# Graph network of eight layers on one core: the first graph layer sums normalised rows before W, and the bit logic runs in products of 128 rows

### What does this kernel compute?

```python
def _L0_gnn_ref(input_features, adj, W, b):
    A = (adj != 0).astype(input_features.dtype)
    hidden = input_features @ W + b
    deg = jnp.sum(A, axis=0)
    return A @ hidden / deg[:, None]

# _L0_ffn: bit logic on every node
a_lo = _decode_nibble(x_bd, ALU_LO)           # argmax of 16 flags x > 0.5; also a_hi, b_lo, b_hi
# two rows (lo, hi) of features: two nibbles and three op flags, the rest zero
y_and = _mlp2(x_ge, and_w1, and_b1, and_w2, and_b2)   # relu(x w1 + b1) w2 + b2, 160 wide; also or, xor
sel = jnp.where(is_and[..., None, None], y_and, jnp.where(is_or[..., None, None], y_or, y_xor))
res_lo = jnp.clip(jnp.round(sel[..., 0, RESULT]), 0, 15).astype(jnp.int32)   # also res_hi
add_lo = 2.0 * jax.nn.one_hot(res_lo, 16, dtype=x_bd.dtype) * amask
out = x_bd.at[..., OUTPUT_LO:OUTPUT_LO + 16].add(add_lo)                     # also add_hi
```

### Which lines change?

The host also passes the transposed adjacency and one packed array of bit logic weights. The first graph layer gets functions of its own: an edge tile (f32r, 128 source rows by 1354 columns) is the moving operand, the two halves of the normalised rows are stationary, and six PSUM banks collect the sum, transposed, over 11 source tiles. The degree is accumulated by the operation that makes the edges. W is applied to the sum afterwards; the bias is folded into W by way of its column sums, with normalised rows that carry an added 1 (`norm`, `shift_weights`). The transposed adjacency has five buffers instead of three. Statistics of x wait for the padding only, and the square root's table is loaded ahead. In the bit logic the features of a row are split into a high and a low part, 128 rows in all with zeros, and meet one weight array of 484 columns in two f32r products per tile with five banks; ReLU moves into VectorE's multiply-and-sum, ScalarE copies the second layer's part, and GpSimd's addition waits for the features.

```diff
-        def turned_edges(n_):
-            return psum[:, turn_bank("L0_gnn", n_), 0:BANK // 2].bitcast(BF16)
-
...
-                    if x == "L0_gnn":
-                        pe.matmul(o, l[0], rr[0], start=st, stop=False)
-                        ins = pe.matmul(o, l[0], rr[1], start=False, stop=sp)
-                    else:
-                        ins = product(pe, o, l, rr, st, sp)
...
-                if x == "L0_gnn":
-                    v.wait_ge(s.adj_loaded[r % NADJ], b["adj_loaded"][r % NADJ] + 16 * (r // NADJ + 1))
-                    v.tensor_scalar(edges[:, r % NPROB, 0:N], ad, 0.0, None, ALU.not_equal).then_inc(s.probs_ready, 1)
-                    return
...
-                if x == "L0_gnn":
-
-                    rows = LAST if r == TILES - 1 else P
-                    v.tensor_reduce(deg_part[:, r, a_:a_ + w_],
-                                    turned_edges(n_)[:, 0:w_ * P].rearrange("p (b n) -> p b n", n=P)[:, :, 0:rows],
...
-            if x == "L0_gnn":
-                v.wait_ge(s.pt_ready, b["pt_ready"] + TILES * NG)
-                vstep(v, v.tensor_reduce(deg[:], deg_part[:, :, 0:TILES].rearrange("p r b -> p b r"), AX.X, ALU.add))
-
-                vstep(v, v.scalar_tensor_tensor(deg[:], valid[:], -1.0, deg[:], ALU.mult, ALU.add))
-                vstep(v, v.tensor_scalar(deg[:], deg[:], 1.0, None, ALU.add))
-                vstep(v, v.reciprocal(row_scale[:], deg[:]))
-                v.wait_ge(s.mixed_taken, b["mixed_taken"] + TILES)
-                for t in range(TILES):
-                    ins = v.scalar_tensor_tensor(resid[:, t, :], unscaled[:, t, :], row_scale[:, t:t + 1],
-                                                 resid[:, t, :], ALU.mult, ALU.add)
-                vstep(v, ins)
-                for t in range(TILES):
-                    row_stats(v, t)
 
...
+        def load_first_weights(q):
+            q.dma_start(zw_raw[:], d["L0_gnn_W"].rearrange("(k p) n -> p k n", p=P)).then_inc(zs.w_loaded, 16)
+            q.dma_start(zb_row[:], d["L0_gnn_b"].rearrange("(o n) -> o n", o=1).to_broadcast([P, D])).then_inc(zs.w_loaded, 16)
+
+        def load_turned_adjacency(q):
+            for j in range(TILES):
+                if j >= NADJ_T:
+                    q.wait_ge(zs.edges_ready, j - NADJ_T + 1)
+                rows = LAST if j == TILES - 1 else P
+                q.dma_start(adj_t_rows[0:rows, j % NADJ_T, :], d["adj_t"][j * P:j * P + rows, :]).then_inc(
+                    zs.adj_loaded[j % NADJ_T], 16)
+
         def load_nibble_weights(q):
+            q.dma_start(nib_raw[:], d["nib"]).then_inc(ns.w_loaded, 16)
+
+        FIRST_BANKS = (6, 7, 0, 1)
+
+        def row_first(j):
+
+            return LAST if j == TILES - 1 else P
+
+        def first_tensor(pe):
+            s = zs
+            pe.wait_ge(s.w_loaded, 32)
+            for kb in range(KD):
+                ins = pe.matmul(psum[:, 7, 0:D], ones[:], zw_raw[:, kb, :], start=kb == 0, stop=kb == KD - 1)
+            ins.then_inc(s.w_step, 1)
+            for j in range(TILES):
+                pe.wait_ge(s.edges_ready, j + 1)
+                pe.wait_ge(s.normed_hi, j + 1)
+                pe.wait_ge(s.normed_lo, j + 1)
+                for c, (at, width) in enumerate(CHUNKS):
+                    for kb in range(KD):
+                        for part, half in enumerate((normed_hi, normed_lo)):
+                            ins = pe.matmul(psum[:, 2 * c + kb, 0:width], half[:, j, kb * P:(kb + 1) * P],
+                                            edges[:, j, at:at + width], start=j == 0 and part == 0,
+                                            stop=j == TILES - 1 and part == 1)
+                        if j == TILES - 1:
+                            ins.then_inc(s.mixed, 1)
+            zt, w = pairs(z_hi, z_lo), pairs(zw_hi, zw_lo)
+            pe.wait_ge(s.w_step, W_STEPS["lo"])
+            for t in range(TILES):
+                rows = row_first(t)
+                pe.wait_ge(s.mixed_lo, 2 * (t // 4) + 2)
+                if t >= 4:
+                    pe.wait_ge(s.rows_used, t - 3)
+                o = psum[0:rows, FIRST_BANKS[t % 4], 0:D]
+                for kb in range(KD):
+                    ins = product(pe, o, zt(slice(None), kb, slice(t * P, t * P + rows)), w(slice(None), kb, slice(None)),
+                                  kb == 0, kb == KD - 1)
+                ins.then_inc(s.rows_ready, 1)
+
+        def first_scalar(a, rows_base):
+            s = zs
+            for j in range(TILES):
+                a.wait_ge(rows_normed, rows_base + j + 1)
+                a.copy(normed_hi[:, j, :], normed[:, j, :]).then_inc(s.normed_hi, 1)
+                if j == 5:
+                    a.wait_ge(s.w_step, W_STEPS["shifted"])
+                    a.copy(zw_hi[:], zw_raw[:]).then_inc(s.w_step, 1)
+            a.wait_ge(ns.w_loaded, 16)
+            a.copy(nib_hi[:], nib_raw[:]).then_inc(ns.w_split, 1)
+            for c, (at, width) in enumerate(CHUNKS):
+                for kb in range(KD):
+                    a.wait_ge(s.mixed, 2 * c + kb + 1)
+                    a.copy(z_hi[:, kb, at:at + width], psum[:, 2 * c + kb, 0:width]).then_inc(s.mixed_hi, 1)
+
+        def first_vector(v, rows_base):
+            s = zs
+
+            def norm(j):
+                v.tensor_scalar(normed[:, j, :], resid[:, j, :], rstd[:, j:j + 1], std[:, j:j + 1],
+                                ALU.mult, ALU.add).then_inc(rows_normed, 1)
+
+            def lo(j):
+                v.wait_ge(s.normed_hi, j + 1)
+                v.tensor_tensor(normed_lo[:, j, :], normed[:, j, :], normed_hi[:, j, :].bitcast(F32),
+                                ALU.subtract).then_inc(s.normed_lo, 1)
+
+            def edge(j):
+                v.wait_ge(s.adj_loaded[j % NADJ_T], 16 * (j // NADJ_T + 1))
+                v.tensor_scalar(edges[:, j, :], adj_t_rows[:, j % NADJ_T, :], 0.0, None, ALU.not_equal, ALU.add,
+                                accum_out=deg[:, j:j + 1]).then_inc(s.edges_ready, 1)
+
+            def shift_weights():
+                v.wait_ge(s.w_step, W_STEPS["summed"])
+                vstep(v, v.scalar_tensor_tensor(zb_row[:], psum[:, 7, 0:D], -1.0, zb_row[:], ALU.mult, ALU.add))
+                for kb in range(KD):
+                    ins = v.scalar_tensor_tensor(zw_raw[:, kb, :], zb_row[:], 1.0 / D, zw_raw[:, kb, :], ALU.mult, ALU.add)
+                ins.then_inc(s.w_step, 1)
+
+            vstep(v, v.engine_nop())
+            for t in range(TILES):
+                ins = v.bn_aggr(mean_var[:, t, :], stats[:, t, :])
+            vstep(v, ins)
+            v.tensor_scalar(var_eps[:], mean_var[:, :, 1], EPS, None, ALU.add).then_inc(var_ready, 1)
+            v.wait_ge(std_ready, 1)
+            vstep(v, v.reciprocal(rstd[:], std[:]))
+            vstep(v, v.tensor_tensor(var_eps[:], mean_var[:, :, 0], rstd[:], ALU.mult))
+            vstep(v, v.tensor_scalar(std[:], var_eps[:], -1.0, 1.0, ALU.mult, ALU.add))
+            v.wait_ge(valid_ready, 1)
+            vstep(v, v.tensor_tensor(std[:], std[:], valid[:], ALU.mult))
+            norm(0)
+            norm(1)
+            for j in range(TILES):
+                if j + 2 < TILES:
+                    norm(j + 2)
+                lo(j)
+                edge(j)
+                if j == 4:
+                    v.wait_ge(consts_ready, 1)
+                    shift_weights()
+                if j == 6:
+                    v.wait_ge(s.w_step, W_STEPS["hi"])
+                    v.tensor_tensor(zw_lo[:], zw_raw[:], zw_hi[:].bitcast(F32), ALU.subtract).then_inc(s.w_step, 1)
+
+            if moe_layers:
+                split_biases(v)
+            v.wait_ge(ns.w_split, 1)
+            v.tensor_tensor(nib_lo[:], nib_raw[:], nib_hi[:].bitcast(F32), ALU.subtract).then_inc(ns.w_split, 1)
+            v.wait_ge(s.edges_ready, TILES)
+            vstep(v, v.scalar_tensor_tensor(deg[:], valid[:], -1.0, deg[:], ALU.mult, ALU.add))
+            vstep(v, v.tensor_scalar(deg[:], deg[:], 1.0, None, ALU.add))
+            vstep(v, v.reciprocal(row_scale[:], deg[:]))
+            for c, (at, width) in enumerate(CHUNKS):
+                for kb in range(KD):
+                    v.wait_ge(s.mixed_hi, 2 * c + kb + 1)
+                    v.tensor_tensor(z_lo[:, kb, at:at + width], psum[:, 2 * c + kb, 0:width],
+                                    z_hi[:, kb, at:at + width].bitcast(F32), ALU.subtract).then_inc(s.mixed_lo, 1)
+            for t in range(TILES):
+                rows = row_first(t)
+                v.wait_ge(s.rows_ready, t + 1)
+                v.scalar_tensor_tensor(resid[0:rows, t, :], psum[0:rows, FIRST_BANKS[t % 4], 0:D],
+                                       row_scale[0:rows, t:t + 1], resid[0:rows, t, :], ALU.mult, ALU.add).then_inc(
+                    s.rows_used, 1)
+                if t >= 1:
+                    v.wait_ge(s.rows_used, t)
+                    row_stats(v, t - 1)
+            v.wait_ge(s.rows_used, TILES)
```

(166 more changed lines are left out.)

157 lines of the change are left out of this document (73 added, 84 removed).

### Where does the old version spend its time?

The page is one execution under the profiler, slowest core; times in us unless marked ns, Lnnn a source line. Parts: engine busy times, 40 slices in busy tenths (PEclk is TensorE's granted clock), DMA queues, the critical chain, the costliest instruction groups (busy, mean ns, idle before and its releaser), DMA issues.

```text
span 1378.9 us, 21125 instructions
## 1 busy us (share of the span) xinstructions
PE 1135.8 (82%) x6863; PEld 985.5 (71%) x6895; DVE 846.7 (61%) x1848; ACT 584.2 (42%) x963; POOL 297.4 (22%) x268
## 2 busy tenths in 40 slices
PE   3915999749999992588489999399989997778998
PEld 3913899738888882588467777288978996677886
DVE  6886556466666665798556666554555467564443
ACT  2402333326767662565155555243333343543110
POOL 3021233112323220000023332003320331251011
PEclk9965999759999996699589999699999998897999
DMA  3422271350101013450611111402210420231000
GB/s 118 154 95 80 75 271 53 104 200 31 38 30 38 30 31 118 168 219 13 227 35 46 42 46 42 137 32 81 69 60 21 189 72 14 84 98 47 24 28 31
DMA packets 56983, 113.46 MB, mean 82 GB/s; under 512 B 9269, under 2 KB 39815, under 8 KB 56141
## 3 DMA queue, kind: packets, MB, share of 16 engines
q1 hardware_dynamic: 46413, 89.84, 18.6%
q0 software_dynamic: 7648, 19.77, 4.6%
q10 hardware_dynamic: 2848, 2.88, 0.6%
HBM read 94.16 MB, written 18.29 MB: 82 GB/s over the span
## 4 chain that ended last, share of the span: by engine, by line
PE 64%; DVE 13%; issue 12%; DMA 5%; POOL 3%; ACT 2%; DVEq 0%; SPq 0%; POOLq 0%; ACTq 0%
PE psum L530 15%; PE psum L532 14%; PE psum L531 14%; PE psum L1376 7%; PE psum L656 3%; PE psum L1359 3%; DMA adj_rows<-in_adj 1%; PE psum L1352 1%; DVE pt_lo L928 1%; PE psum L575 1%; PE psum L1339 1%; DVE stats L537 1%; PE psum L1292 1%; DMA x_rows<-normed 1%; DVE probs L888 1%
## 5 line engine op out<-in xcount | busy, mean ns | idle before, releaser
L1590 DVE TENSOR_TENSOR w_up_lo<-expert_w,w_up_hi 128x1024 fp32r<-128x1024 f32 x116 | 142.0, 1226 | 83.1 <-ACT w_up_hi L1423 77.1
L775 ACT CAST pt_hi<-psum 128x512 fp32r<-128x512 f32 (+1 forms) x165 | 87.4, 552 | 220.7 <-PE psum L656 173.6
L928 DVE TENSOR_TENSOR pt_lo<-psum,pt_hi 128x512 fp32r<-128x512 f32 x132 | 81.0, 640 | 126.3 <-ACT pt_hi L775 126.2
L1022 POOL TENSOR_TENSOR probs<-probs,adj_rows 128x1354 f32<-128x1354 f32 x33 | 96.0, 2909 | 268.2 <-ACT probs L765 268.2
L530 PE MATMUL psum<-values_hi,pt_hi 128*128 128x256 f32 x484 | 141.9, 293 | 10.4 <-DVE pt_lo L928 10.4
L1423 ACT CAST w_up_hi<-expert_w 128x1024 fp32r x116 | 121.3, 1047 | 40.1 <-DVE target_row L1580 26.0
L532 PE MATMUL psum<-values_hi,pt_lo 128*128 128x256 f32 x484 | 137.7, 284 | 0.0
L531 PE MATMUL psum<-values_lo,pt_hi 128*128 128x256 f32 x484 | 137.2, 283 | 0.0
L1674 POOL DMA_INDIRECT y_rows<-slot_y,target_row x58 | 57.4, 990 | 271.1 <-DVE slot_y L1617 271.1
L575 PE MATMUL psum<-ident,normed 128*128 128x128 f32 x154 | 34.5, 393 | 98.8 <-DVE normed L553 75.3
L530 PE MATMUL psum<-w_up_hi,xt_hi 128*128 128x512 f32 x232 | 109.6, 473 | 1.6 <-issue 1.3
(11 more groups left out here) (395 smaller groups left out, 2972.9 us busy)
## 6 DMA issues: line engine op xcount, KB each, us to landing
adj_rows<-in_adj SPq DMA_DIRECT2D x50, 677.0 KB, 4.0
expert_w<-in_L_ffn_W SPq DMA_DIRECT2D x16, 1024.0 KB, 9.6
expert_w<-in_L_ffn_Wgu SPq DMA_DIRECT2D x8, 1024.0 KB, 8.1
gathered<-y_rows SPq DMA_DIRECT2D x8, 512.0 KB, 5.6
expert_w<-in_L_ffn_Wd SPq DMA_DIRECT2D x8, 512.0 KB, 11.5
routed_raw<-in_f_routed_out SPq DMA_DIRECT2D x4, 1024.0 KB, 9.3
x_rows<-normed ACTq DMA_DIRECT2D x2, 1408.0 KB, 12.4
in_raw<-in_f_in SPq DMA_DIRECT2D x2, 1024.0 KB, 8.5
```

What stands on the lines that cost most here:

```text
L775: a.copy(pt_hi[:, n_ % NPT, 0:w_], src).then_inc(s.pt_hi_ready, 1)
L928: v.tensor_tensor(pt_lo[:, n_ % NPT, 0:w_ * P], psum[:, turn_bank(x, n_), 0:w_ * P], pt_hi[:, n_ % NPT, 0:w_ * P].bitcast(F32), ALU.subtra ...
L1022: ins = p.tensor_tensor(probs[:, r % NPROB, 0:N], probs[:, r % NPROB, 0:N], adj_rows[:, r % NADJ, :], ALU.mult)
L1590: v.tensor_tensor(up_lo_of[x][parity][:, :, cols], up_w[:, e, :, cols].rearrange("p o k n -> p (o k) n"), up_hi_of[x][parity][:, :, cols]. ...
```

### How fast was the old version?

| | before |
|---|---|
| median of three runs | 1380.56 us (1376.85 to 1384.88) |
| profiled execution: time, span | 1380.57 us, 1378.9 us |
| TensorE products / VectorE / ScalarE / GpSimd busy | 82% / 61% / 42% / 22% |
| first statistics; `rstd` of the first norm ready | 8.21 us; 14.86 us |
| first graph layer: end of the 11 edge tiles' products; end of the layer's statistics | 72.9 us; 82.5 us |
| bit logic: end of the last addition to the residual; end of its statistics | 121.9 us; about 126 us |
| granted TensorE clock, 20 to 40 / 40 to 70 / 80 to 120 us | 0.83 / 1.00 / 0.50 |
| DMA, 0 to 10 / 40 to 50 / 70 to 80 us | 199 / 199 / 267 GB/s |

### What was expected?

TensorE was taken to set the pace in the first graph layer. Savings of 21 + 4 + 5.5 + 2, about 33 us, from 1380.56 us gave 1347 us, range 1332 to 1363.

### Faster or slower?

The edit saved 3.4% of the run time.

The kernel after takes 1331.45 us (median of four runs, 1330.40 to 1335.84), the kernel before 1382.72 us beside it. The ratio is 0.9661, with a 95% interval of 0.9633 to 0.9689: about 47 us (3.4%) less by the ratio, 51 us by the two medians. That is more than the 33 us forecast.

What follows compares the result with a forecast made beforehand.

Steps and rivals of the forecast that it cites:

- 21 us in the first layer: First graph layer: without transposes, projection ahead of the sum and ScalarE edge copies, it ends near 61 us, 21 us less.
- 4 for the `bits` operation: Bit logic: `bits` took 6.84 us beside GpSimd's addition; with the addition later, below 1 us alone, 4 us net.
- 5.5 for the loop: Bit logic loop: two products of 484 columns at 1.2 GHz are 0.8 us, 11 turns about 11 us, 5.5 us less.
- 2 for fewer small operations: Fewer small operations, listed after the bit logic's loop, were to give 2 us more.
- 6.5 us were added for about three tiles at 1.2 GHz: First layer's sum: 6.5 us added to 11 tiles of about 26.5 us for the slower clock, giving 47 us.
- The start near 14 us: First layer: products start near 14 us, the first normalised row being there at about 12 us instead of 15.
- the tail of 14 us: First layer after the sum: splitting, W, scaling and statistics, paced by VectorE at about 1.05 us a tile, add 14 us.
- Adjacency transfers keep up: First layer's sum: transfers of the adjacency keep up with TensorE's products, given as an estimate.
- later work would wait for it: Bit logic: later VectorE work may wait for GpSimd's moved addition; blocking was part of the 1388 us slower case.
- Slower by way of a clock that stays at 1.2 GHz: First layer: 50 us of sums, 14 of W, end at 82 us; with blocked bit logic and slower next stage 1388 us; slower 0.03.

### Why was the prediction right in direction and too small in size?

The main cause of the gain is the first graph layer: with the new layer and the old bit logic the kernel took 1348.42 us, 30 us less than the kernel before. The new bit logic brings the rest, about 17 us, to 1331.45. The forecast of 33 us was a sum of four terms: 21 us in the first layer, 4 for the `bits` operation, 5.5 for the loop and 2 for fewer small operations. By the two traces they were 27.7, 6.0, 8.9 and 1.3, with 1.0 in the norm between the layers that no term held.

- **The first layer would end 21 us earlier; it ends 27.7 us earlier.** The mechanism was right. 15.4 us of projection and first edges no longer stand ahead of the sum, TensorE's turn on the chain starts 5.3 us earlier, and up to its last product the sum fell from 36.6 to 29.3 us; splitting it and W behind it give 0.4 us back. A tile of the sum took 3.3 us before and takes 2.5: 0.63 us of the difference are the transposes, and the products too became shorter (2.69 to 2.5 us), as forecast (2.3 to 2.6). That TensorE sets the sum's pace is shown: with eleven transposes a tile put back, 6.9 us of work by the old trace, the layer became 6.8 us longer and the kernel took 1340.77 us.
- **The term that was most off in the layer: 6.5 us were added for about three tiles at 1.2 GHz.** The row given for that level was one product at 36.76 us in the old trace; how three tiles follow from it isn't said. Slow products lay there in two stretches, each behind a pause of TensorE (2.7 and 2.6 us), with 2.4 GHz between them. In the new layer the products of the first tile alone run at 1.2 GHz (15.59 to 19.9 us); that tile took 4.5 us instead of 2.5, so the term should have been 2 us. Where one slow product is found late, one looks whether those before it were slow too.
- **The start near 14 us was 1.6 us too early and the tail of 14 us 4.1 us too long.** Rows of x land at 9.3 us and hold the statistics, so the first product begins at 15.59. Behind the last product, at 44.90, the layer needs 9.9 us more: splitting begins 1.95 us ahead of that product, on the parts of the sum that are finished, and behind it VectorE takes 0.72 us a tile for the scaled addition and the statistics, in steps of the chain, where 1.05 had been taken.
- **Adjacency transfers keep up: right, with little to spare.** VectorE's last edges were ready at 39.26 us, and TensorE began that tile at 42.29, so 3 us later. With half of TensorE's products left out, the layer became only 0.8 us shorter: VectorE's 2.14 us a tile and the last transfer, 10.3 us for 74 rows, lie right behind TensorE's 2.5 us.
- **The `bits` operation, 6.83 us beside GpSimd's addition, would give 4 us net; it gives about 6.** It takes 0.89 us with the addition moved, and the addition, which now runs from 65.26 to 71.47 us, falls into the time of the transposes and the first products and holds no VectorE operation there visibly: each `nib_prod` takes 0.32 to 0.33 us during it and after it. The fear that later work would wait for it did not come true. With the addition back behind the norm, the bit logic is 4.2 us longer and the kernel takes 1336.72 us, and a later operation of 44 elements is held until the addition ends. So GpSimd's addition does cost VectorE time there; which operation pays depends on which engine starts first, and on the operation, since others that started within the addition were not held. That moving the addition made `bits` short, and not its smaller weight array, is argued and not shown: with the old array it ended 0.74 us behind the addition in both kernels that have it. The Trainium skill (SBUF — State Buffer, section "SBUF: two separate sides") says that VectorE and GpSimd share one pair of ports as an exclusive lock for VectorE operations in a two-port mode, or with two inputs from SBUF against a GpSimd operation that reads SBUF, and that whichever starts first has it for its whole instruction. The trace agrees for `bits`, which started 0.05 us ahead and kept its 0.89 us while the addition took 6.82 us instead of 6.11, and for the later operation, which started 2.1 us behind the addition and took 4.75 us. That one reads one array from SBUF, so only the first of the two conditions could hold it; no run here shows the mode it ran in.
- **The loop would fall from 16.4 to 11 us; it fell to 7.6.** Two products at 1.2 GHz took 0.81 us a tile, as computed. But they run ahead of VectorE over five banks, TensorE waits for no bank (0.0 us idle before its products), and it rose to 2.4 GHz at about 71 us, while it had stayed at 1.2 before (granted clock 0.50 from 100 to 120 us). The end of the loop is set by VectorE's 0.49 us a tile. With two banks instead of five the loop takes 11.0 us, so the banks are worth 3.4 us, which the forecast had left out. That these 11.0 us are the forecast's own number is luck: eleven times its 0.8 us is 8.9, the rest of its 11 isn't worked out, and with two banks too the clock rose.
- **Fewer small operations would give 2 us; they give 1.3**, 0.7 ahead of the transposes and 0.6 behind the loop. The norm between the layers gives 1.0 us that was not forecast: one operation on 11 elements there took 1.20 us while GpSimd filled constants beside it, and takes 0.18 us now that GpSimd does this elsewhere; with the old bit logic put back it took 1.19 us again.
- **Slower by way of a clock that stays at 1.2 GHz:** the granted clock was 1.00 from 20 to 50 us, so this did not happen.

Open: 3.9 us between the two profiled executions lie in later stages that were not changed; runs of one kernel differ by more, and no run here looks for a cause. Whether `bits` with its old array of 704 weights would be short with the addition moved wasn't tried. Nor does a run take the early statistics and table load (`rstd` ready at 12.02 instead of 14.86 us) or the five adjacency buffers back alone; their share of the first layer's 27.7 us stays open.

### What carries over to other kernels?

Sum over neighbours first and apply the weight matrix to the sum where that takes work off the front of a layer, and let the operand that would need a transpose arrive transposed, as the moving one: here that was worth 28 us of a stage of 82, with an earlier start in it. The transposing of the adjacency is now the host's work and stands in no time here. When such a change makes engines equally fast, look for who is next before taking more off the first; half of TensorE's products were worth 0.8 us. An operation of microseconds on a few hundred elements may be a held one: look what GpSimd runs beside it, and put that where VectorE waits anyway.

### What was not expected of the hardware?

- An operation on 44 elements took 4.75 us instead of 0.19 while GpSimd added 2816 elements a partition beside it; operations on 33, 704 and 22 elements, started earlier within the same addition, took their usual time.
- The transfer of 74 rows (391 KB) took 10.27 us, longer than the median of 8.1 us of the 677 KB tiles of 128 rows beside it. In the kernel before it also took 10.1 us, with the DMA engines 10 to 20% busy. The Trainium skill (DMA: Bandwidth & Descriptors, section "Why a DMA increments its semaphore by 16 and not by 1") says that a transfer uses the largest number of engines up to 16 that divides the slowest dimension of both its sides; by that rule it is two for 74 rows. The busy share of 0.10 to 0.20 of 16 engines fits a few engines; other small transfers were under way, so the number isn't shown.
- Making the edges takes VectorE 1.56 us a tile where it took 0.86 us: the operation now also sums the row and writes f32r instead of bf16. Which of the two costs the 0.7 us was not told apart.
